# A recommender's interaction network on eight cores: the turned copy of h by ScalarE instead of a DMA, four gather slots, layer 0 finished one unit later

**Profile.** One profiled execution on the slowest core, in us unless ns is written; L12 is line 12 of the kernel. 1 busy time (PEld: TensorE's weight loads), 2 busy tenths in 40 slices (PEclk: granted clock), 3 DMA queues, 4 the chain that ended last, 5 costly groups with the idle time before them and its releaser, 6 DMA issues.

```text
span 372.9 us, 3354 instructions; the slowest of 8 cores (355.0 to 372.9 us)
## 1 busy us (share of the span) xinstructions
PE 316.8 (85%) x920; PEld 169.9 (46%) x920; DVE 270.2 (72%) x248; ACT 192.8 (52%) x697; POOL 103.8 (28%) x69
## 2 busy tenths in 40 slices
PE   1887897970998979895998969895998899899997
PEld 0443544430454535462454535452454545465575
DVE  3266867642995699594985689594995799799940
ACT  3141145521716387453936377543956396659623
POOL 4570007300970068101960058200870000000000
PEclk9999699995899989998899989999999999999998
DMA  6579272169205980299016920389016920520000
GB/s 124 152 179 262 102 255 64 47 190 356 78 11 103 365 297 10 56 294 315 8 7 228 342 97 6 47 296 314 16 9 217 327 120 1 172 109 0 3 0 0
DMA packets 17701, 52.03 MB, mean 140 GB/s; under 512 B 3137, under 2 KB 8786, under 8 KB 13970
## 3 DMA queue, kind: packets, MB, share of 16 engines
q1 hardware_dynamic: 14914, 49.83, 41.0%
q0 software_dynamic: 2048, 1.05, 3.2%
q10 hardware_dynamic: 720, 0.93, 1.1%
HBM read 44.53 MB, written 3.08 MB: 128 GB/s over the span
## 4 chain that ended last, share of the span: by engine, by line
DMA 33%; PE 21%; POOL 17%; issue 8%; SPq 7%; DVE 4%; ACT 2%; POOLq 1%; DVEq 0%; ACTq 0%
DMA hs<-hs 25%; POOL gath L433 17%; PE Z_even L764 6%; DMA gath<-table,rows_sb 6%; PE Z_odd L764 6%; PE Z L764 5%; DMA fields_scratch<-gath 3%; SPq L366 2%; SPq L382 2%; PE Z_even L819 1%; DVE low L651 1%; DVE raw L642 1%; SPq L343 1%; DVE plain L642 1%; POOLq L153 1%
## 5 line engine op out<-in xcount | busy, mean ns | idle before, releaser
L433 POOL DMA_INDIRECT gath<-table,rows_sb x64 | 103.1, 1611 | 170.4 <-DVE v L664 124.5
L469 ACT ACTIVATE high<-raw 128x1024 fp32r<-128x1024 f32 (+2 forms) x61 | 60.7, 996 | 114.8 <-DVE raw L642 114.2
L651 DVE TENSOR_TENSOR low<-raw,high 128x1024 fp32r<-128x1024 f32 x53 | 65.0, 1225 | 27.7 <-ACT high L469 27.7
L764 PE MATMUL Z_even<-plain,w_sb 128*128 128x512 f32 x168 | 80.9, 620 | 0.6 <-issue 0.6
L642 DVE TENSOR_TENSOR plain<-xs,hs 128x1024 f32<-128x1024 f32 (+2 forms) x45 | 59.9, 1337 | 7.0 <-ACT hs L478 5.3
L764 PE MATMUL Z_odd<-plain,w_sb 128*128 128x512 f32 x132 | 63.6, 619 | 0.0
L764 PE MATMUL Z<-plain,w_sb 128*128 128x512 f32 x128 | 59.8, 606 | 1.3 <-DVE plain L642 0.7
L642 DVE TENSOR_TENSOR raw<-xh,hs 128x1024 f32<-128x1024 f32 x39 | 46.9, 1219 | 6.1 <-DMA hs<-hs 5.9
L764 PEld LDWEIGHTS Z_even<-plain,w_sb 128*128 128x128 f32 x168 | 32.7, 199 | 35.5 <-issue 32.8
L506 ACT ACTIVATE direct<-direct 128x32 f32<-128x32 f32 x224 | 47.6, 214 | 0.2
L506 ACT ACTIVATION_READ_ACCUMULATOR direct<-direct 128x1 f32 x224 | 41.8, 186 | 0.0
(11 more groups left out here) (81 smaller groups left out, 267.4 us busy)
## 6 DMA issues: line engine op xcount, KB each, us to landing
xs<-fields_scratch SPq DMA_DIRECT2D x14, 1024.0 KB, 10.5
xh<-fields_scratch SPq DMA_DIRECT2D x14, 1024.0 KB, 15.0
y<-fields_scratch SPq DMA_DIRECT2D x7, 512.0 KB, 4.9
xf<-fields_scratch SPq DMA_DIRECT2D x7, 512.0 KB, 8.7
fields_scratch<-gath SPq DMA_DIRECT2D x21, 128.0 KB
hs<-hs SPq DMA_DIRECT2D x7, 384.0 KB, 11.5
xh<-fields_scratch SPq DMA_DIRECT2D x4, 512.0 KB, 8.2
gath<-table,rows_sb POOLq DMA_INDIRECT x64
```

What stands on the lines that cost most here:

```text
L433: nc.gpsimd.indirect_dma_start(gath[:, slot, g * D:(g + 1) * D], None, table, bass.IndirectOffsetOnAxis(rows_sb[:, at:at + 1], 0)).then_in ...
L469: nc.scalar.activation(to, src, ACT.Copy).then_inc(high_done, 1)
L651: nc.vector.tensor_tensor(low[:, place, 0:w], raw[:, of, 0:w], high[:, place, 0:w].bitcast(f32), ALU.subtract).then_inc(low_done, 1)
L764: last = nc.tensor.matmul(Z[:, cols], weights, features[:, cols], start=(at + k == 0), stop=end and k == len(passes) - 1)
```

**Old kernel.**

| | before |
|---|---|
| median of 3 runs | 382.36 us (373.62 to 390.23) |
| profiled execution, its time | 374.71 us |
| its span, slowest core | 372.9 us (cores 355.0 to 372.9) |
| granted TensorE clock of that core | 0.949 |
| TensorE busy | 316.8 us (85%), weight loads 169.9 |
| VectorE busy | 270.2 us (72%) |
| ScalarE busy | 192.8 us (52%) |
| GpSimd busy | 103.8 us (28%) |
| DMA | 52.03 MB, mean 140 GB/s |

**Computes.**

```python
def _cin(x, Ws, bs):                     # x: (2048, 32 fields, 32), h starts as x
    h = x
    for i, (W, b) in enumerate(zip(Ws, bs)):      # W0, W1: (128, H*F); W2: (1, 64*F)
        O, H = W.shape[0], h.shape[1]
        z = jnp.einsum('bhd,bmd,ohm->bod', h, x, W.reshape(O, H, F))
        z = jax.nn.relu(z + b[None, :, None])
        if i < n_layers - 1:
            half = O // 2
            h, direct = (z[:, :half, :], z[:, half:, :])
        else:
            direct = z
        directs.append(direct)
    return jnp.sum(jnp.concatenate(directs, axis=1), axis=-1)

e = jnp.stack([tbl_f[ids[:, f]] for f in range(32)], axis=1)
z = _cin(e, (W0, W1, W2), (b0, b1, b2))           # (2048, 129)
h = jnp.concatenate([z, dense_ctx], axis=1)       # (2048, 145)
h = jnp.maximum(h @ W_top1 + b_top1, 0.0)         # 512
h = jnp.maximum(h @ W_top2 + b_top2, 0.0)         # 256
y = h @ W_top3                                    # (2048, 1)
```

**Modification.** The two transfers that make the turned copy are gone. ScalarE reads the same half of `Z0` from PSUM four more times, 32 partitions each, and writes the turned copy itself, two relus in each of the two units behind the first relus; those now come three units behind the end of layer 0 instead of two (but for step 0). `gath` has four slots instead of three, so a gather waits for the layer-2 product of four steps back; the gather of step 3 waits for layer 0 of step 1. The weights of layers 1 and 2 are loaded later: `w1` behind the first store, `w2q` behind the first far loads.

```diff
--- before.py
+++ after.py
@@ -138,10 +138,10 @@
         return next(q for q, (layer, step, at, n, _) in enumerate(SEQ)
                     if (layer, step) == (1, s) and at <= tile < at + n)
 
-    RING, NRAW = [4, 4], 3
+    RING, NRAW, NGATH = [4, 4], 3, 4
 
     LOW_AFTER = 1
-    ACT_Z0, ACT_Z1, ACT_R, ACT_SUM = 2, 3, 6, 6
+    ACT_Z0, ACT_Z1, ACT_R, ACT_SUM = 3, 3, 6, 6
     CHUNKS = [rows // J for rows in R]
     PE_G, PE_S = 2, 3
     DVE_V, DVE_R = 5, 11
@@ -162,7 +162,7 @@
 
         ids_sb = sb("ids_sb", [P, 1 + GATHERS], i32)
         rows_sb = sb("rows_sb", [P, GATHERS], i32)
-        gath = sb("gath", [P, 3, G_ROWS * D])
+        gath = sb("gath", [P, NGATH, G_ROWS * D])
         xs = sb("xs", [P, 2, NEAR * W])
         xh = sb("xh", [P, NEAR * W])
         y = sb("y", [P, 2, W])
@@ -225,12 +225,12 @@
         top_in = sem("top_in")
         zsx_clear = sem("zsx_clear")
         rows_ready = sem("rows_ready")
-        gathered = [sem(f"gathered_{n}") for n in range(3)]
+        gathered = [sem(f"gathered_{n}") for n in range(NGATH)]
         scratch_in = [sem("scratch_in_even"), sem("scratch_in_odd")]
         y_in = [sem("y_in_even"), sem("y_in_odd")]
         fold_in = [sem("fold_in_even"), sem("fold_in_odd")]
         x_in = [[sem(f"x{i}{i + 1}_in_{n}") for i in range(0, NX, 2)] for n in ("even", "odd")]
-        h_in = [sem("h_turned_in_even"), sem("h_turned_in_odd")]
+        h_turned = sem("h_turned")
         wf_step = sem("wf_step")
         w0_ready = sem("w0_ready")
         w_cut = sem("w_cut")
@@ -324,14 +324,11 @@
             sp.dma_start(ids_sb[:, :], ids).then_inc(ids_in, 16)
             for to, src in ((const_sb[:, :], const), (bias_sb[:, :], bias)):
                 sp.dma_start(to, src).then_inc(small_in, 16)
-            sp.wait_ge(w0_in, 16 * 4)
-            sp.dma_start(w1_sb[:, :, :], w1).then_inc(w1_in, 16)
-            sp.dma_start(w2q_sb[:, :, :], w2q).then_inc(w2_in, 16)
 
 
             def store_fields(s):
                 slot = s % 2
-                sp.wait_ge(gathered[s % 3], 16 * sum(GROUPS[s % 3:s + 1:3]))
+                sp.wait_ge(gathered[s % NGATH], 16 * sum(GROUPS[s % NGATH:s + 1:NGATH]))
                 if s >= 2:
                     if s > 2:
                         wait_y(sp, s - 2)
@@ -340,8 +337,10 @@
                         wait_x_pair(sp, s - 2, pair)
                 qw = WIDE[s] // J
                 for c in range(copies(s)):
-                    sp.dma_start(fields_at(s, c * F, [(qw, P), (1, qw)]), gath[:, s % 3, 0:qw])\
+                    sp.dma_start(fields_at(s, c * F, [(qw, P), (1, qw)]), gath[:, s % NGATH, 0:qw])\
                         .then_inc(scratch_in[slot], 16)
+                if s == 0:
+                    sp.dma_start(w1_sb[:, :, :], w1).then_inc(w1_in, 16)
                 sp.wait_ge(scratch_in[slot], stored_copies(s))
 
 
@@ -372,22 +371,13 @@
                 sp.dma_start(xf[:, s % 2, :, 0:hw], fields_at(s, 0, [(hw, P), (F // 2 * w, 2), (1, hw)]))\
                     .then_inc(fold_in[s % 2], 16)
 
-            def turn_h(s):
-
-                sp.wait_ge(h_ready, 2 * (s + 1))
-                if s == 0:
-                    sp.wait_ge(h_first_half, 2)
-                w = WIDE[s]
-                for to, first, n in ((0, TURN, P - TURN), (P - TURN, 0, TURN)):
-                    sp.dma_start(hs[to:to + n, s % 2, 1, 0:w], hs[first:first + n, s % 2, 0, 0:w])\
-                        .then_inc(h_in[s % 2], 16)
-
             def load_far(s):
                 for i in range(NEAR, NX, 2):
                     load_x_pair(s, i)
 
             store_fields(0)
             load_far(0)
+            sp.dma_start(w2q_sb[:, :, :], w2q).then_inc(w2_in, 16)
             for s in range(STEPS):
                 if s + 1 < STEPS:
                     store_fields(s + 1)
@@ -395,7 +385,6 @@
                     load_x_pair(s + 1, 0)
                     load_fold(s + 1)
                     load_x_pair(s + 1, 2)
-                turn_h(s)
                 if s == 0:
                     load_far(1)
                 if s >= 2:
@@ -422,12 +411,14 @@
             pool.wait_ge(rows_ready, 1)
 
             for s in range(STEPS):
-                slot = s % 3
+                slot = s % NGATH
                 if s == 2:
                     pool.wait_ge(x_selected, 2)
-                if s >= 3:
-                    pool.wait_ge(scratch_in[(s - 3) % 2], stored_copies(s - 3))
-                    pool.wait_ge(v_done, s - 2)
+                if s == 3:
+                    pool.wait_ge(h_ready, 4)
+                if s >= NGATH:
+                    pool.wait_ge(scratch_in[s % 2], stored_copies(s - NGATH))
+                    pool.wait_ge(v_done, s - NGATH + 1)
                 for g in range(GROUPS[s]):
                     at = FIRST[s] // J + g
                     nc.gpsimd.indirect_dma_start(
@@ -477,6 +468,18 @@
                 for part in range(2):
                     nc.scalar.activation(hs[part * H:part * H + n, s % 2, 0, 0:w], Z0[0:n, 0:w], ACT.Relu,
                                          bias=bias_sb[0:n, B_0:B_0 + 1]).then_inc(h_ready, 1)
+
+            def turn_layer0(s, half):
+
+                w = WIDE[s]
+                if s == 0:
+                    act.wait_ge(h_first_half, 2)
+                for part in range(2):
+                    to, first = half * H + part * TURN, (1 - part) * TURN
+                    nc.scalar.activation(hs[to:to + TURN, s % 2, 1, 0:w], Z0[first:first + TURN, 0:w], ACT.Relu,
+                                         bias=bias_sb[first:first + TURN, B_0:B_0 + 1]).then_inc(h_turned, 1)
+                if half == 0:
+                    return
                 if s >= 2:
                     act.wait_ge(summed, sum(CHUNKS[:s - 1]))
                 nc.scalar.activation(direct[H:O, s % 2, 0:w], Z0[H:O, 0:w], ACT.Relu,
@@ -543,6 +546,9 @@
                 for s in range(STEPS):
                     if q == END[0][s] + (ACT_Z0 if s else 0):
                         finish_layer0(s)
+                    for half in range(2):
+                        if q == END[0][s] + (ACT_Z0 if s else 0) + 1 + half:
+                            turn_layer0(s, half)
                     if q == END[1][s] + ACT_Z1:
                         finish_layer1(s)
                     if s < STEPS - 1 and 0 <= q - END[1][s] - ACT_SUM < CHUNKS[s]:
@@ -600,7 +606,7 @@
 
             def factors(q):
                 layer, s, at, n, _ = SEQ[q]
-                slot, nth = s % 2, s // 2 + 1
+                slot = s % 2
                 t, i = divmod(at, NX) if layer else (0, x_of(at))
                 if is_fold(q):
                     wait_fold(dve, s)
@@ -617,7 +623,7 @@
                     if s == 0:
                         dve.wait_ge(h_first_half, 2)
                 elif layer:
-                    dve.wait_ge(h_in[slot], 32 * nth)
+                    dve.wait_ge(h_turned, 4 * (s + 1))
                 elif i == 0:
                     wait_y(dve, s)
                 if i >= NEAR or not layer:
@@ -661,7 +667,7 @@
                 if s:
                     dve.wait_ge(s_done, s)
                 qw = WIDE[s] // J
-                nc.vector.tensor_tensor(v2[:, 0:qw], G[:, 0:qw], gath[:, s % 3, 0:qw], ALU.mult).then_inc(v_done, 1)
+                nc.vector.tensor_tensor(v2[:, 0:qw], G[:, 0:qw], gath[:, s % NGATH, 0:qw], ALU.mult).then_inc(v_done, 1)
 
 
             def last_direct():
```

**Estimate beforehand.** A loop through SyncE's queue, not an engine, was taken as the bound. Gains of 21 (full steps), 9 (70 to 105 us) and 5 (start), less 2 (weights), make 33: profiled 373 to 340 us, put at 345, between 333 and 360.

**Outcome.** Run time went down by 10.1%.

The changed kernel takes 335.82 us, the median of ten runs (333.15 to 338.23), against 375.13 us for the kernel before in ten runs. The ratio is 0.899, with a 95% interval of 0.893 to 0.904: 10% faster. In some executions of a kernel a few cores are granted a lower clock and the time is longer: the ratios leave these executions out, the medians do not, and a run that had no others (358.38 us, three slots) is not compared. In the profiled executions the span of the slowest core fell from 372.9 to 334.9 us, the mean of the eight from 363.6 to 330.3. The cores stood 17.9 us apart there before, and stand 6.7 us apart now.

A forecast was written before the change was run, and what follows sets the result against it.

The forecast's parts named there:

- the loop in SyncE's queue: Full steps: turned copy behind store and loads, store behind gather, gather behind `v`, `v` behind the copy; this bounds the kernel.
- removing the transfer removes its wait: VectorE's wait for the turned copy, 37.9 us over the kernel, goes; not all of it is gain.
- the worst wait: VectorE's longest stand for the turned copy: 11.8 us, put in the worst full step, against 4.12 us in a full one.
- The four relus and their later place: Each step: some 35 us more ScalarE work in all; one unit later lets one high part ahead; charged 1.5 us a step.
- The five full steps: Each loses 4.1 us of wait and about 1.6 of lower clock, less 1.5 for relus: 4.2 us, 21 for five.
- the wait and the clock: In a full step: 4.1 us of VectorE's wait and about 1.6 us of matmuls at the lower clock are saved.
- The stretch from 70 to 105 us: TensorE is idle 11 us there at a clock of 0.85; a gain of 9 us was taken.
- the far loads become the next limit there: Between 70 and 105 us the far loads limit next, so 9 us was taken where TensorE idles 11.
- The start: The stretch from 30 to 45 us, TensorE 3.6 us idle at a clock of 0.77, gives 5 us.
- the later weight load: Loading the layer-1 weights later costs 2 us.
- From the profile to the time: The sum gave 340 us; since earlier runs spread upward by 4%, the time was put at 345 us.
- The strongest way to the other side: Relus hold up high parts of layer 1's two last cut units, all 35 us waited: about 376 us; chance of slower 0.03.

**Why the prediction was right, and which terms were off.**

**The outcome and its main cause.** Forecast were 345 us (333 to 360) and faster; measured 335.8 us against 375.1 before, 10% less. The main cause is the loop in SyncE's queue, which the prediction named: the turned copy of `h` was issued behind the store and the near loads of the next step, that store waited for the gather, the gather waited for a slot that `v` (the layer-2 product) frees, and `v` stood behind the first product with the turned copy. On core 0, the slowest before, one round of it was 42.5 us: 21.6 from `v` to the end of the gather, 5.1 for the store and the issue of the near loads, 14 for the flight of the copy, and 1.8 around the copy's issue and the product that reads it. A full step took 42.4 us there, and takes 35.9 us now. With only the fourth slot, and the copy left as two transfers in SyncE's queue, the kernel took 348.3 us beside 373.1, with full steps of 36.2 us. With the fourth slot and the copy issued by ScalarE's queue instead of made by relus it took 334.0 us, as fast as the change. With the relus and only three slots, so that the loop was cut at the copy alone, it took 341.8 us. So it is neither the engine that makes the copy nor the transfer as such: it is what the copy was queued behind. The same transfers from the same queue landed in 11.5 us (median) in the kernel before and in 3.9 us with four slots. What the whole change has over the fourth slot alone, 6.7 us of span by the mean of the cores, lies between the first two layer-2 products (31.0 us, now 24.1), where a short step left no time for the flight; in the full steps the cost of the relus and the gain from their later place cancel out.

**The claim that removing the transfer removes its wait.** It held: VectorE's 37.9 us of waiting for the turned copy are gone. It was not the only way: the fourth slot alone left 9.8 us of that wait, all of it ahead of the second `v`. The 11.8 us that the prediction named as the worst wait stood in the second short step, not in a full one; the interval that it stood in gained 12.7 us.

**The four relus and their later place, charged with 1.5 us a step together.** This is the term that was mis-sized. The relus alone cost about that: with the copy by a transfer from ScalarE's queue, and the direct half one unit earlier, a full step takes 34.1 us, with the relus 35.9: 1.8 us, of the 4.4 us that four relus take. But the later place gives back more. With the relus one unit earlier and all else as in the change, a full step takes 38.2 us, 2.3 more. Both together, from the fourth slot alone (36.2 us) to the whole change (35.9), gave 0.3 us a full step where 1.5 was charged. The prediction saw that one high part would go ahead of the relus, and gave the place no price of its own. One of 32 partitions takes as long as one of 64, which the profile of the changed kernel shows by shape:

```profile
L479 ACT ACTIVATE hs<-Z,bias_sb 32x1024 f32<-32x1024 f32 x28 | 31.0, 1107 | 0.7
...
L469 ACT ACTIVATE hs<-Z,bias_sb 64x1024 f32<-64x1024 f32 x14 | 15.5, 1109 | 5.2 <-PE Z L770 4.8
```

**The place, by the time of the kernel.** With the relus one unit earlier the kernel takes 348.5 us, as much as with the fourth slot alone (348.3). That the two are equal is chance: the relus save time once, in the short steps (by the mean of the cores 25.6 us between the first two `v` instead of 31.0), and cost 2 us in each full one, and the mean span of the cores is 344.6 us with them and 337.0 without. The later place takes 12.7 us off this, to 336 us.

**The five full steps, forecast at 21 us.** Measured on the slowest core before: 6.5, 6.6, 6.5, 3.5 and minus 0.5, together 22.6 us. That the sum came out is partly luck: 4.2 us in each of five was forecast, and it was 6.5 in three of them and nothing in the last, in which no gather is left, and by the mean of the cores the five gained 17.6 us and not 21. For a full step of core 0 the wait and the clock were forecast at 5.7 us, and the fourth slot alone gave 6.2 (42.4 to 36.2), so on that core the miss lies mostly in the charge for the relus; by the mean of the cores the slot gave 3.2 (39.5 to 36.3).

**The stretch from 70 to 105 us, forecast at 9 us.** It was undersized. The interval between the first two layer-2 products fell from 36.5 to 23.8 us, and the next one from 39.8 to 36.5: 16 us on core 0, 14 us by the mean of the cores. That the far loads become the next limit there did come true: VectorE still stands 3.06 us ahead of the first product that reads the far fields on the slowest core, and with three slots instead of four it stood 10.33 us on core 4 instead of 1.90 (the trace names no releaser; the load was issued 8.5 us later), which is all that the fourth slot is worth once the copy is off the queue (341.8 us against 335.8).

**The start, forecast at 5 us less 2 for the later weight load.** Up to the first layer-2 product core 0 gained 3.6 us, the mean of the cores 2.1 us, and core 1 lost 2.7, so the 3 us of both together came out by size only. The 2 us for the load were not there: with the weights loaded early, as before, the kernel takes 334.8 us, the same, and the first `v` comes at 51.5 us instead of 51.3 by the mean. What gives the gain at the start stays open.

**From the profile to the time.** The sum gave 340 us, and 5 us were added because runs of the kernel before spread upward. They should not have been: ten runs of the changed kernel lie between 333.2 and 338.2 us. The metric is the slowest core, and its span gained 38 us where the mean gained 33. Full steps took 42.4 us on core 0 and 38 to 41 us on cores 1 and 3 before; they take 35.9 to 36.4 us on all three now, and the eight cores end within 6.7 us in the profiled execution (3.4 to 10.3 in the others) instead of 17.9. That the change would draw the cores together was not forecast. Why they stood apart is not shown: with the fourth slot alone they are still 9.5 to 15.0 us apart.

**The strongest way to the other side, ScalarE's relus in the way of the high parts.** The prediction feared that VectorE and TensorE would wait for all 35 us of the relus. The mechanism is real, and small: at the earlier place a full step is 2.0 us longer with the relus than without (38.2 against 36.2), at the later one 1.8 us, so five full steps lose 9 to 10 us and not 35. Even at the earlier place the kernel stays 7% faster than before.

**What bounds the kernel now.** From `v` to `v` in a full step TensorE is busy 35.0 of 35.9 us, at a granted clock of 1.00. Without the relus between the high parts its modelled busy time fills the 34.1 us that the step then takes, and the chain that ended last holds nothing else there. So about 1.8 us of a full step belong to ScalarE's order of work, and TensorE's own work is the next limit. A kernel with relus in the short steps and the transfer in the full ones was not tried.

**What to carry to other kernels.**

When a wait for a transfer ends late, look first at what the transfer was queued behind and follow that to its own wait; if the path comes back to where it began, the step time is the length of the loop, and cutting it at its cheapest edge can give most of the gain (here one more slot, 25 of 39 us). On an engine that feeds two others, the place of an added operation in the order can be worth more than the operation costs: here 2.3 us a step for one unit of place, against 1.8 us for four relus. A measured time that agrees with the sum does not say that the terms do: here the full steps gained 6.5 us where 4.2 was forecast, and the mean core less than the slowest.

**What the runs showed of the hardware.**

The landing of a transfer from SBUF to SBUF (384 and 128 KB in a full step) depended on what was in flight: 11.5 us (median) behind 3 MB of loads, with the DMA engines 97% busy; 3.9 us (median of core 3) from the same queue with these loads out of the way, at 61%; 7.0 us (median of core 0) from ScalarE's queue, there right behind the far loads. A relu over 1024 columns took 1107 ns for 32 partitions and 1109 ns for 64, so by these two figures a copy made in four quarters costs about twice what two halves would; that was not run. The Trainium skill, in "ScalarE: Activation LUTs", section "What ACT_TABLE_LOAD costs", gives about 280 ns and 0.833 ns for each column of a 128-partition tile with a pointer for the bias; an estimate by that is 1133 ns for 1024 columns and 707 ns for 512. The trace, with 32 partitions, agrees within some 4%: 1107 and 678 ns.
